# Storing the result of a perceiver layer: one transfer, or one per batch

### What does this kernel compute?

```python
def reference(x, ctx, ...):
    x = x + xattn(layernorm(x), ctx, ctx, w_q, w_k, w_v, w_o)
    x = x + attn(layernorm(x), Wq1, bq1, Wk1, bk1, Wk2, bk2, Wproj, bproj)
    x = x + ffn(layernorm(x), Wg, W1, W2)
    return x                       # (4, 128, 128) float32, 256 KB

# the end of ffn
    for e in range(E):
        gate = jnp.where(tok2exp == e, weights, 0.0)
        h = gelu(xt @ W1[e]) @ W2[e]
        out = out + gate[:, None] * h
```

### What does the change do?

SyncE waits for the batches in the order 2, 3, 0, 1, and issues a store of one batch (128 rows of 512 bytes, 64 KB) behind each wait. The last wait is for all four stores.

```diff
-            for b in range(B):
+            for b in GROUPS[1] + GROUPS[0]:
                 sp.wait_ge(y_step[b], 1 if b in GROUPS[0] else NE)
-            sp.dma_start(out.rearrange("b t d -> t b d"), y_sb[:]).then_inc(stored, 16)
-            sp.wait_ge(stored, 16)
+                sp.dma_start(out[b], y_sb[:, b, :]).then_inc(stored, 16)
+            sp.wait_ge(stored, 16 * B)
```

### Where does the old version spend its time?

One profiled execution on the slowest core, in us unless ns is written; L12 is line 12 of the kernel. 1 busy time (PEld: TensorE's weight loads), 2 busy tenths in 40 slices (PEclk: granted clock), 3 DMA queues, 4 the chain that ended last, 5 costly groups with the idle time before them and its releaser, 6 DMA issues.

```text
span 131.2 us, 2165 instructions
## 1 busy us (share of the span) xinstructions
PE 115.3 (88%) x756; PEld 89.7 (68%) x756; DVE 88.6 (68%) x242; ACT 64.5 (49%) x164; POOL 21.9 (17%) x46
## 2 busy tenths in 40 slices
PE   0499999979799999999998993289989999999990
PEld 0244544326488898897998992247779888999990
DVE  0069559974348548548537589852999999998890
ACT  3017799612946658568553250016622893433530
POOL 4054640000000000000002057223432000000320
PEclk9999999999999999999999999755699999999999
DMA  3999999940000000000000000000000000000002
GB/s 84 357 426 418 421 358 305 322 128 7 0 0 2 0 5 0 0 0 0 5 0 0 5 0 0 0 0 0 0 0 7 0 0 0 2 0 5 0 5 87
DMA packets 6317, 9.68 MB, mean 74 GB/s; under 512 B 544, under 2 KB 4768, under 8 KB 5792
## 3 DMA queue, kind: packets, MB, share of 16 engines
q1 hardware_dynamic: 5776, 9.25, 20.5%
q10 hardware_dynamic: 528, 0.26, 0.7%
HBM read 9.25 MB, written 0.26 MB: 72 GB/s over the span
## 4 chain that ended last, share of the span: by engine, by line
PE 75%; DVE 15%; DMA 3%; ACT 3%; issue 1%
PE head_ps L670 10%; PE score_ps L767 7%; PE score_ps L563 7%; PE score_ps L648 7%; PE turn_ps L659 6%; PE turn_ps L781 6%; PE score_ps L584 5%; PE score_ps L572 5%; DMA ctxk_sb<-in_ctx_t 3%; PE score_ps L781 3%; PE misc_ps L701 3%; PE score_ps L640 3%; DVE Kc_sb L1037 3%; PE misc_ps L682 2%; ACT probs L414 2%; DVE Kc_sb L1032 1%
## 5 line engine op out<-in xcount | busy, mean ns | idle before, releaser
L414 ACT ACTIVATE probs<-score_ps,negmax 128x128 f32<-128x128 f32 x64 | 17.4, 392 | 7.7 <-DVE negmax L986 7.7
L767 PE MATMUL score_ps<-xfT,w_sb 128*128 128x256 f32 x64 | 18.1, 415 | 0.0
L474 ACT ACTIVATE probs<-score_ps 128x512 f32<-128x512 f32 x16 | 9.5, 598 | 15.6 <-PE score_ps L767 15.5
L670 PE MATMUL head_ps<-v_sb,probsT 128*128 128x65 f32 x120 | 15.2, 270 | 0.4 <-DVE ctx_sb L1002 0.4
L670 PEld LDWEIGHTS head_ps<-v_sb,probsT 128*128 128x128 f32 x120 | 14.6, 192 | 0.7 <-issue 0.7
L317 POOL TENSOR_TENSOR rstd<-mv,minus_half 128x2 f32<-128x2 f32 (+1 forms) x5 | 3.9, 786 | 63.2 <-DVE mv L894 63.2
L563 PE MATMUL score_ps<-ctxk_sb,wk_sb 128*128 128x512 f32 x16 | 9.0, 728 | 5.0 <-DMA ctxk_sb<-in_ctx_t 5.0
L767 PEld LDWEIGHTS score_ps<-xfT,w_sb 128*128 128x128 f32 x64 | 12.2, 209 | 1.3
L986 DVE TENSOR_REDUCE negmax<-score_ps 128x4 f32<-128x512 f32 x16 | 10.2, 682 | 2.2 <-PE score_ps L648 2.2
L648 PE MATMUL score_ps<-kT_sb,qT_sb 64*128 64x128 f32 x128 | 10.9, 294 | 0.0
L648 PEld LDWEIGHTS score_ps<-kT_sb,qT_sb 64*128 64x128 f32 x128 | 8.2, 186 | 3.8 <-issue 3.4
(11 more groups left out here) (176 smaller groups left out, 202.0 us busy)
## 6 DMA issues: line engine op xcount, KB each, us to landing
ctx_sb<-in_ctx SPq DMA_DIRECT2D x4, 1024.0 KB, 11.0
w_sb<-in_w SPq DMA_DIRECT2D x1, 1024.0 KB, 7.7
wk_sb<-in_w_k SPq DMA_DIRECT2D x2, 256.0 KB, 3.9
wv_sb<-in_w_v SPq DMA_DIRECT2D x1, 512.0 KB, 5.7
wq_sb<-in_w_q SPq DMA_DIRECT2D x1, 512.0 KB, 10.3
wo_sb<-in_w_o SPq DMA_DIRECT2D x1, 512.0 KB, 15.7
ctxk_sb<-in_ctx_t ACTq DMA_DIRECT2D x1, 256.0 KB, 4.2
x_sb<-in_x SPq DMA_DIRECT2D x1, 256.0 KB, 4.9
```

The lines of the kernel that those rows point to most:

```text
L414: a = nc.scalar.activation(probs[:, i % 4, j, :], score_ps[i % 4][:, j * T:(j + 1) * T], ACT.Exp, bias=negmax[:, i, j:j + 1])
L474: nc.scalar.activation(gelu_sb[:, m % 4].rearrange("p a b -> p (a b)"), score_ps[m % 2][:], ACT.Gelu).then_inc(gelu_done, 1)
L670: m = nc.tensor.matmul(pv_bank[i][:, j * (HD + 1):(j + 1) * (HD + 1)], probsT[:, i % 2, j, :], v_sb[:, b, 8 * hf + 2 * j + par, :], start= ...
L767: mm = nc.tensor.matmul(score_ps[m % 2][:, f * n * T:(f + 1) * n * T], w1_sb[:, e, f * P:(f + 1) * P], xfT[:, GROUPS[g][0]:GROUPS[g][0] + ...
```

### What were the times without the change?

| | us |
|---|---|
| median of 3 runs | 133.67 (133.49 to 133.78) |
| the profiled execution, its own time | 133.14 |
| its span in the profile | 131.2 |
| TensorE busy | 115.3 (88%) |
| VectorE busy | 88.6 (68%) |
| share of the chain that ended last: TensorE, VectorE, DMA | 75%, 15%, 3% |

### What was expected?

A short chain bounds the end: VectorE's last sum, SyncE's store issue, its landing. Last issue 128.84 plus 1.66 gives 130.50 against 130.86, 0.36 us less: 133.3 us, 8 times in 10 between 133.0 and 133.8.

### Faster or slower?

The kernel now needs 0.76% more time.

With four stores the kernel took 135.03 us (median of 20 runs, 133.26 to 135.88) against 133.38 us before (20 runs, 132.92 to 134.23). The ratio is 1.0076, with a 95% interval of 1.0046 to 1.0106 (the medians of all runs differ by 1.2%). That ratio leaves out runs more than 1.5% above the fastest, and here this cuts into the kernel's own behaviour: 5 runs lie between 133.26 and 133.68, no run between there and 134.85, and 15 runs from 134.85 to 135.88 (median 135.20). The kernel before shows no such gap. The profiled execution is one of the upper group: its own time is 135.40 us, its span 133.3.

What follows compares the result with a forecast made beforehand.

Steps and rivals of the forecast that it cites:

- VectorE and TensorE are done at the same times, and SyncE's issues set the pace: Kernel's tail: results come within 0.9 us; SyncE paces four issues at about 0.45 us, the last starting near 128.84.
- A store of 64 KB lands 1.66 us after its issue, a quarter of the flow plus fixed ends: Last store: 0.92 us ahead of its bytes, 0.28 flow, 0.46 behind; 1.66 us from issue to landing instead of 2.5.
- Nothing ahead of the tail is touched: Before the tail: the change acts only behind TensorE's last matmul, so nothing earlier adds to the 0.36 us gain.
- The end of the store is the end of the kernel: Kernel's end: the last store landing at 130.50 instead of 130.86 counts wholly as 0.36 us less.
- The forecast's way to the slower side: Last store: its 2.5 us is mostly fixed, so landing 131.34, 134.15 us in all; slower by over 0.2%, chance 0.11.

### Why was the prediction wrong?

It said 133.3 us, 0.36 us less, on four steps. Measured were 135.03 us, against 133.38 before. The main cause is an instruction fetch of 16 KB, a transfer of an engine's own code, which belongs to a jump at the end of TensorE's program: with four stores the last one came behind it and landed 3.9 us after its issue, where 1.66 was forecast.

**VectorE and TensorE are done at the same times, and SyncE's issues set the pace.** Right for the moments at which the issues begin: the results were ready by 128.30 us, and SyncE began the last issue at 128.96; forecast was 128.84. But that issue itself took 0.84 us, not the 0.43 us that the forecast went by.

**A store of 64 KB lands 1.66 us after its issue, a quarter of the flow plus fixed ends.** The term is right by itself and missed in this kernel. Where no instruction fetch fell among them, in a kernel whose TensorE and VectorE have no jump at their end, each of four stores landed in 1.6 us, and the time from VectorE's last sum to the landing was 2.16 us, against 2.41 with a single store: a gain of 0.25 us where 0.36 was forecast. In the changed kernel's profiled run the last store took 2.3 us more than those 1.6: 0.41 in the longer issue, 1.6 in waiting for its last rows, and some 0.3 between the last row and the landing.

**"Nothing ahead of the tail is touched", and only the store moves in it.** Nothing ahead of it was touched, but this is the step that failed: the sum put at nothing what else uses the DMA engines in the tail. TensorE ends with a jump over a branch of code that doesn't run (its branch instruction takes 3.31 us with one store, 3.49 with four), and a second instruction fetch of 16 KB follows it, about 2 us behind VectorE's last sum. The DMA row of the kernel before that the forecast went by had it in view: the 205 GB/s of the slice at 130.40, right behind the store's bytes, is this fetch. It occupies one DMA engine for 0.94 us in one trace and 1.57 in the other. With one store the last bytes had passed at 130.44, just as the fetch began. The fourth of the four stores has its first byte only at 130.29, behind the fetch of 130.25, and eight rows of 512 bytes, one engine's share, moved only from 131.81 on; the landing moved from 130.84 to 132.92, 2.1 us later. The last issue began 0.60 us later than the single one (128.96 against 128.36). The other rows had gone by 130.65 and the last of the eight at 132.26, so the wait for these eight, 1.6 us, is the largest part. That they shared their engine with the fetch is inferred from their number and from the moment at which they start; no view names an engine.

Three other kernels bear this out. With a single store issued 0.84 us later the kernel took 2.11 us more, and its last six rows too came behind the 16 KB fetch, so the moment of the last rows does it and not the number of stores. With four stores and only TensorE's jump moved away from the end, no fetch of 16 KB came near the stores, and the slowest of them landed in 1.9 us. With only VectorE's jump moved away, the 16 KB fetch was there, 0.5 us behind the last store's bytes, and the slowest store landed in 1.7 us.

The Trainium skill, "Runtime: NRT & Kernel Launch", section "Instruction fetch mechanics", states that a taken branch to code outside the current window forces a DMA fetch before execution goes on. The trace agrees, with the 3.31 us of TensorE's branch and 2.8 us between VectorE's jump and its next instruction. The Trainium skill, "DMA: Bandwidth & Descriptors", section "Queues, rings and completion order", states that a DMA engine takes turns between the queues it has work for, and finishes a whole packet of one before it goes to the next. The trace is in line with this: the fetch runs for 1.57 us, and the store's eight rows start at its end.

**The end of the store is the end of the kernel.** Also wrong, and it would have cost most of the gain even without the collision. Before the change the store had landed at 130.84 and VectorE, fetching behind its own jump, was back at 130.85; an earlier landing had some 0.1 us to give (an estimate from the ends of the two engines' last steps, 131.01 and 130.91). With two stores of two batches SyncE was through at 131.39, the barrier waited for VectorE until 131.62, and the kernel took 133.72 us against 133.51 (ratio 1.0011, 0.9994 to 1.0029). In these traces the end didn't come before VectorE's exit, whatever the store did.

The long fourth issue may be what decides the collision; this is argued, not shown. The first byte came 0.49 us behind the end of that issue and the flow took 0.36 us; with an issue of 0.43 us instead of 0.84 the last row would have passed near 130.24, an estimate from these numbers, about when the fetch of 130.25 began; late rows of the third store, until 130.12, could have pushed it back. And with the long issue but no wait the landing would still have come near 131.0 (130.65 and the 0.37 us from last byte to landing seen without fetches), no sooner than the 130.84 of the single store.

The forecast's way to the slower side was that a store's time doesn't shrink with its size. It does: 2.3 us for 256 KB and 1.6 us for 64 KB in the two kernels without the jumps at the ends. The loss came by a way that was not among those named.

What stays open. The two groups of runs (5 of 20 near 133.5 us, 15 near 135.2) fit a fetch that comes behind the last rows in some runs and ahead of them in others, but no run of the lower group has been profiled with four stores. The fourth issue took 0.84 us in the profiled run instead of 0.43. This came while an 8 KB fetch, VectorE's, ran from 129.07 to 129.66, yet in the kernel with VectorE's jump alone such a fetch left the issue at 0.43 us. The cause of that 0.4 us is not settled. Nor is it how the kernel before stayed clear of the fetch by so little in all of its 40 runs, none of them above 134.23 us. With a single store the fetch began within 0.01 us of the end of a store's packet in both traces (130.44, and 131.38 where the store was later), as if it had waited for rows that its engine already held; that would explain it, and no view shows it.

### What carries over to other kernels?

Before moving a transfer to the end of a kernel, list everything that uses the DMA engines there, the instruction fetches too, and see how far the transfer's last byte is from them: here a fetch began right behind the last byte of the single store, and four stores, the last of them later, lost 1.8 us (the median of the upper 15 runs against the kernel before). In the rows of the DMA view such a fetch is a lone number behind or among those of the transfer. A far jump at the end of an engine's program can cost twice, as its fetch competes with the stores and as the engine's late exit holds the final barrier; check which engine reaches the barrier last before shortening the store. Splitting a last store has little to give where the results come together: four results within 0.9 us, at one issue per 0.45 us, gave 0.25 us where nothing collided.

### What did the runs show of the hardware?

- In these traces a store landed only behind its very last rows. One 16 KB fetch of 0.94 us came ahead of the last six rows of a single store, and it landed after 4.1 us instead of 2.5.
- The first instruction behind VectorE's jump comes 2.8 to 3.2 us after the jump, and in five traces 1.82 to 1.89 us after its 8 KB fetch starts. TensorE's branch instruction takes 3.3 to 4.1 us.
- With no fetch among them, four stores of 64 KB were issued 0.41 to 0.47 us apart, each had its first byte 0.5 us after its issue's end, and landed 1.6 us after its issue.
